# A two-layer graph network: the last step done by four node tiles at a time instead of head by head

**Trace summary.** How to read it: one execution, slowest core, us unless ns; L and a number is a source line. 1 busy time by engine, 2 the same in 40 slices (tenths; PEclk the granted TensorE clock), 3 DMA queues, 4 the chain that set the end, 5 groups by cost and what they waited for, 6 DMA issues and landing times.

```text
span 2447.0 us, 46244 instructions
## 1 busy us (share of the span) xinstructions
PE 2081.6 (85%) x10682; PEld 1564.7 (64%) x10683; DVE 1817.4 (74%) x4269; ACT 1485.7 (61%) x5784; POOL 1446.4 (59%) x1468
## 2 busy tenths in 40 slices
PE   0589999999947898898888898848999999999993
PEld 0247777777736777677776776625666666666662
DVE  8993333333327899999999999776888778888886
ACT  2125666666627777777777777446666656666650
POOL 4446777777776555555555555136666656666640
PEclk9999999999978999999999999978999889999995
DMA  7143333333329899999999999023333333333351
GB/s 232 76 190 109 131 130 130 130 138 130 121 92 336 296 308 306 311 301 309 303 302 309 310 306 289 14 68 104 87 89 89 85 82 85 87 88 88 84 66 53
DMA packets 153333, 413.85 MB, mean 169 GB/s; under 512 B 40848, under 2 KB 53045, under 8 KB 153282
## 3 DMA queue, kind: packets, MB, share of 16 engines
q0 software_dynamic: 79360, 301.93, 39.0%
q1 hardware_dynamic: 73922, 111.33, 14.0%
HBM read 328.69 MB, written 84.60 MB: 169 GB/s over the span
## 4 chain that ended last, share of the span: by engine, by line
PE 47%; DVE 21%; DMA 11%; issue 10%; ACT 5%; DVEq 3%; POOL 2%; SPq 0%; ACTq 0%; POOLq 0%
PE ps L1317 15%; DMA arena<-sorted_edges 8%; PE ps L1467 7%; PE ps L1303 5%; PE ps L1455 4%; PE ps L1439 3%; DVE gmx L1178 3%; PE ps L1442 3%; DVE arena L1016 2%; DVE sc L1030 2%; DVE arena L1023 2%; PE ps L1350 2%; PE ps L1424 2%; PE ps L1353 2%; DVE work L888 1%
## 5 line engine op out<-in xcount | busy, mean ns | idle before, releaser
L575 POOL DMA_INDIRECT arena<-node_row,idxC x464 | 463.5, 999 | 274.3 <-DVE arena L1207 140.6
L512 POOL DMA_INDIRECT sorted_edges<-work,idxA x416 | 412.5, 991 | 137.0 <-issue 134.2
L1317 PE MATMUL ps<-w_sb,arena 128*128 128x256 f32 x1664 | 386.7, 385 | 0.0
L987 DVE TENSOR_TENSOR work<-ps,b_bc 128x512 f32<-128x512 f32 x208 | 144.0, 692 | 323.1 <-PE ps L1317 323.1
L1317 PEld LDWEIGHTS ps<-w_sb,arena 128*128 128x128 f32 x1664 | 307.6, 190 | 71.9 <-issue 34.2
L532 POOL DMA_INDIRECT work<-node_kvx,idxB x232 | 234.4, 1010 | 167.0 <-issue 48.5
L532 POOL DMA_INDIRECT arena<-node_kvx,idxB x232 | 230.1, 992 | 163.0 <-issue 51.5
L1467 PE MATMUL ps<-arena,hq 128*128 128x260 f32 x928 | 276.7, 424 | 36.3 <-DVE work L1173 36.3
L644 ACT ACTIVATE work<-work 128x256 f32<-128x256 f32 x416 | 188.7, 500 | 189.9 <-DVE work L987 189.9
L1178 DVE TENSOR_REDUCE gmx<-ps 128x4 f32<-128x1024 f32 x232 | 282.9, 1219 | 26.3 <-PE ps L1442 26.3
L1350 PE MATMUL ps<-arena,work 128*128 128x256 f32 x928 | 252.1, 395 | 57.7 <-issue 38.6
(11 more groups left out here) (185 smaller groups left out, 4335.9 us busy)
## 6 DMA issues: line engine op xcount, KB each, us to landing
arena<-sorted_edges SPq DMA_DIRECT2D x232, 260.0 KB, 5.0
arena<-in_edge_attr SPq DMA_DIRECT2D x25, 512.0 KB, 3.7
node_kvx<-arena SPq DMA_DIRECT2D x24, 384.0 KB, 2.3
arena<-node_row,idxC POOLq DMA_INDIRECT x464, 2.8
sorted_edges<-work,idxA POOLq DMA_INDIRECT x416, 2.4
sorted_edges<-arena SPq DMA_DIRECT2D x25, 260.0 KB, 2.1
sorted_edges<-arena SPq DMA_DIRECT2D x1, 6240.0 KB, 20.8
arena<-node_kvx,idxB POOLq DMA_INDIRECT x232, 5.3
```

The costliest lines, as they stand in the source:

```text
L512: pool.indirect_dma_start(rec_dram[:, :], bass.IndirectOffsetOnAxis(ap=idxA[:, st.slot(8), c:c + 1], axis=0), recA[:, st.slot(8), c, :], N ...
L575: pool.indirect_dma_start(row1_g[:, st.slot(16), j, :], None, row1_dram[:, :], bass.IndirectOffsetOnAxis(ap=idxC[:, batch(st).slot(4), st. ...
L1317: ins = pe.matmul(ps[:, 5 + t, half * H:(half + 1) * H], hidT[:, r, m, half, t * P:(t + 1) * P], w2_sb[:, m, :], start=m == 0, stop=m == 1)
```

**Old kernel.**

| | us |
|---|---|
| median of 3 runs | 2450.12 |
| lowest, highest | 2446.22, 2458.9 |
| the profiled execution, its own time | 2449.37 |
| its span in the profile | 2447.0 |
| VectorE busy | 1817.4 (74%) |
| TensorE matmul busy | 2081.6 (85%) |

**Reference program.**

```python
def _L1_gnn_ref(x, W, a_l, a_r, row, col):
    n = x.shape[0]
    h = (x @ W).reshape(n, NHEAD, OUT_FEATS)          # 4 heads of 64
    e = leaky_relu((a_l * h).sum(-1)[row] + (a_r * h).sum(-1)[col], 0.2)
    m = jax.ops.segment_max(e, row, num_segments=n)
    ex = jnp.exp(e - m[row])
    denom = jax.ops.segment_sum(ex, row, num_segments=n)
    att = ex / (denom[row] + 1e-16)
    msg = att[:, :, None] * h[col]
    return jax.ops.segment_sum(msg, row, num_segments=n).reshape(n, NHEAD * OUT_FEATS)

x = x + _L0_gnn_ref(relu(layernorm(x)), ...)
x = x + _L1_gnn_ref(relu(layernorm(x)), W, a_l, a_r, src, dst)
```

**Modification.** The 100 instructions of `finish` are replaced by 14: for each of seven spans (six of four tiles, one of one tile) a multiplication of the accumulator, in its place, by the reciprocals broadcast over 64 features, and an addition of the result to the residual, in its place. The multiplication of a span is put ahead of the addition of the span before. `out_ready` is raised by four once for each span of four tiles; the stores stay as they are.

```diff
             link(dve.tensor_scalar(den[:, :, :], accv[:, :, :, HD1], TINY, None, ALU.add))
             link(dve.reciprocal(den[:, :, :], den[:, :, :]))
 
-            def finish(st):
-                i = st.n
-                for h in range(NH1):
-                    cols = slice(h * HD1, (h + 1) * HD1)
-                    ins = dve.scalar_tensor_tensor(tile(xs, i)[:, cols], tile(acc1, i)[:, h * HE:h * HE + HD1],
-                                                   tile(den, i)[:, h:h + 1], tile(xs, i)[:, cols], ALU.mult, ALU.add)
-                ins.then_inc(s("out_ready"), 1)
-
-            run(dve, NT, 5, 0, finish)
+            spans = [(i, min(i + 4, NT)) for i in range(0, NT, 4)]
+
+            def scale(i, j):
+                v = accv[:, i:j, :, 0:HD1]
+                dve.tensor_tensor(v, v, den[:, i:j, :].unsqueeze(3).to_broadcast([P, j - i, NH1, HD1]),
+                                  ALU.mult).then_inc(s("out_scaled"), 1)
+
+            scale(*spans[0])
+            for n, (i, j) in enumerate(spans):
+                if n + 1 < len(spans):
+                    scale(*spans[n + 1])
+                dve.wait_ge(s("out_scaled"), n + 1)
+                x_t = xs[:, i:j, :].rearrange("p t (h d) -> p t h d", d=HD1)
+                dve.tensor_tensor(x_t, x_t, accv[:, i:j, :, 0:HD1], ALU.add).then_inc(s("out_ready"), j - i)
```

**Outcome.** The edit hardly moved the run time (-0.32%).

| | before | after |
|---|---|---|
| median us, 11 runs each | 2451.54 | 2444.8 |
| lowest, highest | 2443.44, 2458.9 | 2438.56, 2449.34 |
| profiled execution: own time, span | 2449.37, 2447.0 | 2441.2, 2438.9 |

The ratio of the times is 0.9968, with a 95% interval of 0.9957 to 0.998: 7.8 us less, between 4.9 and 10.5. (The two medians alone are 6.7 us apart.) The change makes the kernel faster by about 0.3%, within the half per cent.

What follows compares the result with a forecast made beforehand. VectorE alone was taken to set the end: its last step falls from 24.3 to about 14.3 us, less up to 0.7 us given back by the stores. 2450.1 - 9.3 gives about 2440.8 us, range 2434 to 2449.

Steps and rivals of the forecast that it cites:

- The price of the large instructions: VectorE's last step: 1.03 ns an element and about 0.16 us fixed; twelve of 1,024 and two of 256 elements, about 14.3 us.
- The strongest fear: VectorE's last step: broadcast or head-strided operand takes twice the time per element; fourteen instructions about 26 us, kernel about 2452.
- the removed 24.3 us: VectorE's old last step: 100 instructions of 64 elements, 0.22 to 0.27 us apart, mostly the fixed part of an instruction.
- The tail: Last two stores, issued about 0.4 us apart instead of 1.1: small one waits for large, may give back up to 0.7 us.

**Why the prediction was right, and what it missed.**

**The time.** 2440.8 us was forecast, in a range of 2434 to 2449; the median of 11 runs is 2444.8. Of the 4 us between them 1.4 are the starting point: the forecast began at 2450.1 us, the median of three runs of before, and that of eleven is 2451.54. A gain of 9.3 us was forecast, within half a per cent of the kernel; measured are 7.8 us, with an interval of 4.9 to 10.5. In the two traces the end of the kernel, from the first instruction after the last edge group to the end of the span, shrank by 9.05 us (30.6 to 21.5).

**The main cause.** VectorE alone sets the end of this kernel, and its last step fell from 24.25 us to 14.4. Of these 9.85 us, 4.6 came from constant addresses (with them alone the old 100 instructions took 19.67 us), and 5.3 from 14 wide plain instructions in place of 100 short fused ones. Run eight times in a row, the two forms make kernels of 2621.28 and 2539.67 us, 81.6 apart, or 10.2 a pass. The step was short of elements and rich in instructions: the plain operations start 1.135 us apart for 1,024 elements and 0.34 for 256, which is 1.035 ns an element and 0.075 us for the instruction. The new form pays for 12,800 elements and 14 instructions, 13.2 + 1.1 us; it passes over every element twice and is still the shorter one.

**The price of the large instructions** was taken by a straight line through two sizes of before (425 ns for 260 elements, 694 for 520), with 0.09 us of overlap. It gave 1.21 us for one of 1,024 elements and 14.3 us in all; measured are 1.22 and 14.4, with the reciprocals broadcast and the heads 65 apart. The strongest fear, an operand broadcast or strided at half the rate, did not come true. It had also been priced too low, at 26 us: 12,800 elements at 2.07 ns are 26.5 us, and with 0.075 for each of 14 instructions 27.5. The Trainium skill, "Vector Engine (DVE) Microarchitecture Reference", section "Measured stream behaviour on trn2", Rate slope and fixed cost, states nearly the same two numbers for built-in one- and two-source operations: 1.0417 ns per column and about 75 ns for each instruction after overlap. For the plain operations this case's trace agrees, with 1.035 ns and 0.075 us.

**What the removed 24.3 us were** was put down for the most part to the fixed part of a short instruction. That holds for 13 us, little over half, and one part was overlooked. With the same 100 instructions, but constant addresses and no loop, the step took 19.67 us: 4.6 us were the register instructions (65 to 110 ns each, two ahead of nearly every instruction with a variable tile) and the turns of the loop, which no run separates. Of the 19.67 us the 6,400 elements at 1.035 ns are 6.6, and the rest, 0.13 us for each of the 100 instructions, is their fixed part. The total was right because it was read from the trace as a whole. By this account of it constant addresses alone would have brought nothing, and they bring almost half of the step's gain. The rows of before did show it: the first instructions were 0.22 us apart and the last 0.27, and the prediction named the difference without asking for its cause.

**The fused instruction with its column of scalars is dearer than a plain one.** Two hundred plain instructions of 64 elements with constant addresses took 27.2 us, 0.136 apart, where the fused one needs 0.197. Other stages of the kernel before point to the column as the reason: a fused instruction with a number in its place took 192 ns for 32 elements, as good as a plain one (183), which at 1.035 ns an element makes 225 for 64, and the one with the column took 280. That is read from rows and not isolated by a run. So the sum of the change is: no late addresses (4.6 us) and fewer fixed parts (100 x 0.13 replaced by 14 x 0.075, 12 us), less 6.6 us for the second pass over the elements; that makes 10.0, where 9.85 are measured. The two-operation form at the old width cost 2.9 us more than the old step.

**The tail gave back 0.8 us**, a little over what was forecast (up to 0.7). The last large store and the small one behind it are issued closer together, but the small one moves only once the large one has moved. In seven kernels that end with the small store the span ends 5.9 to 6.1 us after the issue of the last large store is over, whether the small one is issued 0.4 or 1.2 us behind it. With the small store first this is 3.3 us, and the span ended 3.7 us after VectorE's last instruction instead of 6.05. The small one is slow by itself: its 53 KB move at 25 GB/s with a share of 0.07 of the 16 DMA engines busy, about one of them, where a large store moves at 342 GB/s with 0.98. The Trainium skill, "DMA: Bandwidth & Descriptors", Queues, rings and completion order, says that on each DMA engine the descriptors of a ring are consumed in order. The traces before and after agree: the small store's 24 GB/s come only after the last 290 to 300 GB/s of the large one.

**What no run settles** is the 1.2 us between the 9.05 us of the traces and the 7.8 of the times. It lies well within the interval. The eight traces, whose stages before are the same program, reach the den addition between 2412.8 and 2420.8 us, and that spread of 8 us is as large as the gain.

**What to carry to other kernels.**

Before small instructions are merged, split their distance from start to start into three: the elements at their rate, the fixed part, and what the sequencer does between them. Here that was 0.07, 0.13 and, on average, 0.05 us. Each has a cure of its own: a fused operation passes over the elements once, wider instructions are fewer, and constant addresses need no register instructions. The fused form here could not be widened, as each head of each tile has its own column of scalars; the plain form could, and won though it passes twice.

If a chain ends in stores, put the small odd one first. Behind a large store the small one made the kernel end about 2.7 us later than the large one alone does (5.9 to 6.1 us after the large one's issue against 3.3), and the way from the last edge group to the end became 2.35 us shorter when it went first (19.2 us against 21.5).

**What the runs showed of the hardware.**

The same fused instruction of 64 elements starts 0.197 us after its neighbour with constant addresses and 0.27 us with a variable tile in a loop, where two register instructions of 65 to 110 ns go ahead of nearly each. The first 39 instructions of the old step, only 20 of them with constant addresses, took 7.73 us (0.198 each) even so, and the last 40 took 10.9 us.

The trace shows that VectorE's sequencer works ahead of it, and that this lead is used up. These are the instructions of the old step that started from 2417 to 2421.5 us, and from 2417 to 2425.2 (DVEq is VectorE's sequencer; "- x1" and "- x20" are the ones with a variable tile):

```profile
L1226 DVE SCALAR_TENSOR_TENSOR xs<-work,den,xs x21: 279/280/285, 2417.5 to 2421.4; 128x64 f32<-128x64 f32 x20, - x1
L1226 DVEq FUSED_REGOPS  x16: 65/93/110, 2419.4 to 2421.5; - x16
...
L1226 DVE SCALAR_TENSOR_TENSOR xs<-work,den,xs x40: 279/280/285, 2417.5 to 2425.2; 128x64 f32<-128x64 f32 x20, - x20
L1226 DVEq FUSED_REGOPS  x40: 65/93/110, 2419.4 to 2425.1; - x40
```

The first register instruction starts at 2419.4 us, two us ahead of the instruction that needs it. When the first variable one had started, there had been register instructions for eight; 3.7 us later, 40 for 20, and nothing was left of the lead. From there on two register instructions stand between any two of VectorE's, which start 0.27 us apart. So the first instructions with variable addresses ran here as if they cost nothing, and the later ones did not.
